# Three-stage transformer kernel: the seams between its stages reordered

### Which function is being tuned?

```python
x = layernorm(x + linear_attention(x))      # 32 heads, relu(q), relu(k), relu(v), then projection
x = layernorm(x + mixture(x))
x = layernorm(x + softmax_attention(x))     # one head of 256, biases on q, k and v
x = layernorm(x + latent_mixture(x))        # 8 small experts, top 2, and a shared MLP of 1024

def mixture(x):                             # x: 8192 rows
    w = softmax(x @ router_w.T + router_b)  # 8 experts, the last is a no-op
    top = the two largest of w per row
    for e in range(7):                      # at most 1024 rows each, the first ones by row number
        out[rows of e] += w[rows of e, e] * (relu(x[rows of e] @ experts_inter[e]) @ experts_out[e])
    out += x * w[:, 7] * (7 in top)
```

### What does the change do?

- First stage, last two batches: the routing of batch 6 comes after its successor's last projection; the norm of batch 7's rows, done on VectorE before, is done on GpSimd; the top two are found from the logits instead of from the softmax weights, and the gates are computed in a function of their own (`find_gates`) after the mask or after the slots; the weights of expert 0 are loaded during the last batch, into tiles that the first stage shares with the second.
- Second stage: `results` holds half an expert; the rows of batch 0 are loaded and scaled there, and during the last expert GpSimd gathers 16 tiles of results of the first six experts and VectorE adds them to batch 0. The q and k weights of the third stage are loaded there.
- Third stage: at the start only the seventh expert's results are gathered for batch 0, 8 indirect DMAs in place of 16, in two halves; the first two `q` products stand between the transposes of the two halves; TensorE gets 20 and 12 products of zeros (`keep_busy`) in its start.
- The zero rows behind the results are written for one more expert's length (1024 rows), since the early gather is pointed there for what it leaves to the late one.

```diff
+def keep_busy(pe, out, zeros, count):
+
+    for _ in range(count):
+        pe.matmul(out, zeros[:, 0:P], zeros[:], start=True, stop=True)
...
-            ("mixT", 0), ("mixT", 1), ("proj", 0), ("proj", 1), ("logitT", 0), ("ids", 0), ("proj", 2), ("proj", 3), ("x1T", 2), ("x1T", 3),
+            ("mixT", 0), ("mixT", 1), ("proj", 0), ("proj", 1), ("ids", 0), ("proj", 2), ("proj", 3), ("logitT", 0), ("x1T", 2), ("x1T", 3),
             ("inv", 0), ("slots", 0)]
-    TAIL = [("ln", 0), ("logit", 0), ("logit", 1), ("logitT", 0), ("norm", 0), ("norm", 1), ("ids", 0), ("slots", 0), ("inv", 0)]
+    TAIL = [("logit", 0), ("logit", 1), ("logitT", 0), ("norm", 0), ("norm", 1), ("ids", 0), ("slots", 0), ("inv", 0)]
...
+    SCALED, ROUTE_STEPS = 1, 1 + TOP_STEPS + 1
+    GATE_STEPS = 7
...
+            sp.wait_ge(xT_split, PIECES * BATCHES)
+            sp.dma_start(first_in[:], d["w_in"][0:C, :].rearrange("(a p) n -> p a n", p=P)).then_inc(win_in, 16)
+            sp.wait_ge(bank_full, number(BATCHES - 1, ("mixT", 1)) + CH)
+            sp.dma_start(first_out[:], d["w_out"][0:INTER, :].rearrange("(a p) n -> p a n", p=P)).then_inc(wout_in, 16)
...
+                if isinstance(i, int) and i == BATCHES - 1:
+                    pool.wait_ge(route_chain, ROUTE_STEPS * (i - 1) + SCALED)
...
+            scale_rows(BATCHES - 1)
...
-                v.tensor_tensor(logit[:], logit[:], across(row_m[:], EXPERTS), ALU.subtract).then_inc(logit_done, 1)
+                v.tensor_tensor(shifted[:], logit[:], across(row_m[:], EXPERTS), ALU.subtract).then_inc(logit_done, 1)
+                top_two(v, chain, first[:], second[:], logit[:], falling[:], (row_m[:], row_s[:]), row_m[:], (key0[:], key1[:]), found=True)
+
                 v.wait_ge(exp_done, i + 1)
+                chain.then(v.scalar_tensor_tensor, second[:], expd[:], 0.0, second[:], ALU.is_gt, ALU.mult)
+                if not (isinstance(i, int) and i == 0):
+                    v.wait_ge(slots_stored, 32 * i)
+                chain.wait()
+                v.tensor_tensor(mask[:], first[:], second[:], ALU.add).then_inc(mask_done, 1)
+                assert chain.n == ROUTE_STEPS, chain.n
+
+            def find_gates(i):
+
+                chain = Chain(v, gate_chain, i * GATE_STEPS)
+                v.wait_ge(mask_done, i + 1)
                 chain.step(v.tensor_reduce(row_s[:], expd[:], AX.X, ALU.add))
                 chain.then(v.reciprocal, row_s[:], row_s[:])
                 chain.then(v.tensor_tensor, weight[:], expd[:], across(row_s[:], EXPERTS), ALU.mult)
-                if not (isinstance(i, int) and i == 0):
-                    v.wait_ge(slots_stored, 32 * i)
-                top_two(v, chain, first[:], second[:], weight[:], falling[:], (gates[:, 0, :], gates[:, 1, :]), row_m[:], (key0[:], key1[:]))
-
-                chain.then(v.scalar_tensor_tensor, second[:], weight[:], 0.0, second[:], ALU.is_gt, ALU.mult)
-                chain.wait()
-                v.tensor_tensor(mask[:], first[:], second[:], ALU.add).then_inc(mask_done, 1)
-
-                v.wait_ge(mask_done, i + 1)
+                chain.then(v.scalar_tensor_tensor, key1[:], first[:], LOWEST, weight[:], ALU.mult, ALU.add)
+                chain.step(v.tensor_reduce(gates[:, 0, :], weight[:], AX.X, ALU.max))
                 chain.step(v.tensor_tensor(gates[:, 2, :], mask[:, :, REAL], weight[:, :, REAL], ALU.mult))
-                assert chain.n == ROUTE_STEPS, chain.n
+                chain.then(v.tensor_reduce, gates[:, 1, :], key1[:], AX.X, ALU.max)
+                assert chain.n == GATE_STEPS, chain.n
...
-                    elif kind == "ln" and isinstance(i, int) and i == BATCHES:
-                        chain = Chain(v, ln_chain, 0)
-                        v.wait_ge(stats_done, TILES * i)
-                        norm_scale(v, chain, stats[:], scale[:], shift[:], tmp[:])
...
+                        if not (isinstance(i, int) and i == BATCHES):
+                            find_gates(i - 1)
...
+                in_win = [k for k in range(len(pieces)) if k % len(places) < 2]
+                sp.wait_ge(later_split, in_win[-1] + 1)
+                for raw, name in wqk_raw[0:2]:
+                    sp.dma_start(raw, d[name].rearrange("(a p) n -> p a n", p=P)).then_inc(wqk_in, 16)
+                for raw, name in wqk_raw[2:4]:
+                    sp.dma_start(raw, d[name].partition_broadcast(P)).then_inc(wqk_in, 16)
...
-                                 results[:, bass.ts(h, HTILES), :]).then_inc(results_stored, 16)
-
-            load_in(0)
-            load_out(0)
...
+            sp.dma_start(pre[:], d["x1"][0:SEQ, :].rearrange("(t p) c -> p t c", p=P)).then_inc(first_in, 16)
...
+            pool.wait_ge(table_chain, TABLE_STEPS)
+            pool.wait_ge(bank_full, group(REAL - 2, OUT_B))
+            pool.wait_ge(results_stored, 32 * (REAL - 1))
+            for n in range(EARLY):
+                a, t = divmod(n, TILES)
+                if n >= HTILES:
+                    pool.wait_ge(early_added, n - HTILES + 1)
+                pool.indirect_dma_start(xs[:, HTILES + n % HTILES, :], None, d["ys"],
+                                        bass.IndirectOffsetOnAxis(ap=early_slots[:, a, t:t + 1], axis=0),
+                                        bounds_check=TRASH + P - 1, oob_is_err=False).then_inc(early_in[n % HTILES], 16)
...
+            for t in range(TILES):
+                last = act.activation(pre[:, t, :], pre[:, t, :], ACT.Copy, scale=first_gates[:, 2, t:t + 1])
+            last.then_inc(pre_kept, 1)
...
             def store_pairs(e, h, turn):
-                if not (isinstance(e, int) and e == 0):
-                    v.wait_ge(results_stored, 32 * e)
+                if not (isinstance(e, int) and e == 0 and h == 0):
+                    v.wait_ge(results_stored, 32 * e + 16 * h)
                 for j in range(HTILES // 2):
                     bank, n = turn.take()
                     v.wait_ge(bank_full, n + 1)
-                    t = HTILES * h + 2 * j
-                    v.tensor_copy(results[:, t:t + 2, :], ps[:, bank, :].rearrange("p (t c) -> p t c", c=C)).then_inc(bank_free, 1)
+                    v.tensor_copy(results[:, 2 * j:2 * j + 2, :], ps[:, bank, :].rearrange("p (t c) -> p t c", c=C)).then_inc(bank_free, 1)
+                    if isinstance(e, int) and e == REAL - 1 and h == 0:
+                        for n in range(HTILES // 2):
+                            add_early(2 * ICH - EARLY_SKIP + HTILES // 2 * j + n)
+
+            def find_late():
+
+                chain = Chain(v, table_chain, 0)
+                v.wait_ge(first_in, 48)
+                chain.step(v.tensor_copy(slot_f[:], first_slots[:].bitcast(I32)))
...
+                chain.step(v.tensor_tensor(nearest[:], late_f[:, 0, :], late_f[:, 1, :], ALU.min))
+                chain.then(v.tensor_scalar, late_slots[:], nearest[:], 0.0, None, ALU.add)
...
+            def add_early(n):
+
+                a, t = divmod(n, TILES)
+                if n == 0:
+                    v.wait_ge(pre_kept, 1)
+                v.wait_ge(early_in[n % HTILES], 16 * (n // HTILES + 1))
+                if a:
+                    v.wait_ge(early_added, n - TILES + 1)
+                v.scalar_tensor_tensor(pre[:, t, :], xs[:, HTILES + n % HTILES, :], first_gates[:, a, t:t + 1], pre[:, t, :], ALU.mult, ALU.add).then_inc(early_added, 1)
...
+                        if end and ICH * h + k >= EARLY_SKIP:
+                            add_early(ICH * h + k - EARLY_SKIP)
...
-            sp.dma_start(wqT_raw, d["wqT1"].rearrange("(a p) n -> p a n", p=P)).then_inc(wqk_in, 16)
-            sp.dma_start(wkT_raw, d["wkT1"].rearrange("(a p) n -> p a n", p=P)).then_inc(wqk_in, 16)
-            load_rows(0)
-            sp.dma_start(bq_row, d["bq"].partition_broadcast(P)).then_inc(biases_in, 16)
-            sp.dma_start(bk_row, d["bk"].partition_broadcast(P)).then_inc(biases_in, 16)
+            sp.wait_ge(results_stored, 32 * REAL)
...
+            def gather_late(h):
+
+                for t in range(HTILES * h, HTILES * (h + 1)):
+                    rows, arrived = rows_of(0, t)
+                    pool.indirect_dma_start(rows[:, 0, :], None, d["ys"],
+                                            bass.IndirectOffsetOnAxis(ap=late_slots[:, t:t + 1], axis=0),
+                                            bounds_check=TRASH + P - 1, oob_is_err=False).then_inc(arrived, 16)
+
+            pool.wait_ge(results_stored, 32 * REAL)
+            gather_late(0)
...
-            gather(0)
+            gather_late(1)
...
-            for h in range(HALVES):
-                keep(0, h)
             act.wait_ge(wqk_full, 1)
             act.activation(wqk_hi[:], ps[:, 4:6, 0:C], ACT.Copy).then_inc(wqk_hi_done, 1)
             act.activation(wv_hi[:, :, C:WIDE], ps[:, 4:6, C:WIDE], ACT.Copy).then_inc(wqk_hi_done, 1)
-            for t in range(TILES):
+            for t in range(HTILES):
                 norm_x2(0, t)
```

(92 more changed lines are left out.)

90 lines of the change are left out of this document (52 added, 38 removed).

### Where does the old version spend its time?

One profiled execution on the slowest core, in us unless ns is written; L12 is line 12 of the kernel. 1 busy time (PEld: TensorE's weight loads), 2 busy tenths in 40 slices (PEclk: granted clock), 3 DMA queues, 4 the chain that ended last, 5 costly groups with the idle time before them and its releaser, 6 DMA issues.

```text
span 1985.5 us, 35384 instructions
## 1 busy us (share of the span) xinstructions
PE 1850.5 (93%) x11696; PEld 1619.0 (82%) x11728; DVE 1359.2 (68%) x3178; ACT 872.3 (44%) x1623; POOL 846.6 (43%) x1144
## 2 busy tenths in 40 slices
PE   7999998399999986999999999999999999999996
PEld 6888887288888975878878878878878878878885
DVE  5688887644444436876886786786786786786664
ACT  4445554323333334355445445445445445444443
POOL 4267777531111013265265255255255256255054
PEclk9999999599999987999999999999999999999998
DMA  3111221322233232121112112112112113111011
GB/s 133 65 64 64 85 86 44 107 72 88 89 96 100 81 111 62 33 71 59 43 60 70 43 51 80 40 47 86 38 49 87 38 49 86 36 52 54 11 43 65
DMA packets 81004, 130.98 MB, mean 66 GB/s; under 512 B 11200, under 2 KB 62016, under 8 KB 80736
## 3 DMA queue, kind: packets, MB, share of 16 engines
q1 hardware_dynamic: 71984, 104.96, 15.7%
q0 software_dynamic: 8880, 24.26, 5.1%
HBM read 104.52 MB, written 24.67 MB: 65 GB/s over the span
## 4 chain that ended last, share of the span: by engine, by line
PE 44%; DVE 6%; issue 5%; POOL 4%; ACT 3%; POOLq 0%; DVEq 0%; DMA 0%; ACTq 0%
PE c_ps L118 10%; PE c_ps L120 9%; PE c_ps L119 9%; PE c_ps L127 3%; PE c_ps L128 3%; PE c_ps L129 3%; PE c_ps L1924 2%; PE c_ps L1985 2%; PE c_ps L1987 1%; PE c_ps L1986 1%; POOL c_pool_tmp L97 1%; ACT c_x L1526 1%; DVE c_place L1755 1%; DVE c_tmp L97 1%; DVE c_shared_place L1842 1%
## 5 line engine op out<-in xcount | busy, mean ns | idle before, releaser
L1465 POOL TENSOR_TENSOR c_place<-c_shared_place,c_place 128x512 fp32r<-128x512 f32 x256 | 326.0, 1301 | 195.0 <-ACT c_place L1642 109.9
L1456 POOL DMA_INDIRECT c_gathered<-expert_results,c_slots x112 | 112.4, 1004 | 326.7 <-DVE c_pre L1691 303.2
L1842 DVE SCALAR_TENSOR_TENSOR c_shared_place<-c_ps,c_shared_place 128x512 f32<-128x512 f32 x256 | 170.4, 683 | 48.8 <-ACT c_shared_place L1634 48.6
L118 PE MATMUL c_ps<-c_place 128*128 128x256 f32 (+1 forms) x520 | 149.2, 287 | 16.6 <-DVE c_place L1860 9.8
L127 PE MATMUL c_ps<-c_downT_hi,c_place 128*128 128x256 f32 x512 | 149.8, 293 | 8.9 <-POOL c_place L1465 8.9
L1642 ACT ACTIVATE c_place<-c_shared_place 128x512 fp32r<-128x512 f32 x128 | 80.3, 630 | 171.6 <-DVE c_shared_place L1842 170.6
L120 PE MATMUL c_ps<-c_place 128*128 128x256 f32 (+1 forms) x520 | 147.9, 284 | 0.0
L119 PE MATMUL c_ps<-c_place 128*128 128x256 f32 (+1 forms) x520 | 147.8, 284 | 0.0
L1021 POOL DMA_INDIRECT b_xs<-x_rows,expert_tokens x56 | 57.8, 1032 | 204.8 <-PE b_ps L1153 143.6
L128 PE MATMUL c_ps<-c_downT_lo,c_place 128*128 128x256 f32 x512 | 142.6, 278 | 0.0
L129 PE MATMUL c_ps<-c_downT_hi,c_place 128*128 128x256 f32 x512 | 142.4, 278 | 0.0
(11 more groups left out here) (404 smaller groups left out, 6106.6 us busy)
## 6 DMA issues: line engine op xcount, KB each, us to landing
c_x2T<-score_rows SPq DMA_DIRECT2D x64, 512.0 KB, 5.3
a_xT_raw<-xT SPq DMA_DIRECT2D x8, 1024.0 KB, 6.4
a_x_rows<-x SPq DMA_DIRECT2D x8, 1024.0 KB, 5.6
x_rows<-a_x SPq DMA_DIRECT2D x8, 1024.0 KB, 4.4
c_pre<-x_rows SPq DMA_DIRECT2D x8, 1024.0 KB
out<-c_x SPq DMA_DIRECT2D x16, 512.0 KB, 3.0
b_win_raw<-w_in SPq DMA_DIRECT2D x7, 1024.0 KB, 5.8
b_wout_raw<-w_out SPq DMA_DIRECT2D x7, 1024.0 KB
```

What stands on the lines that cost most here:

```text
L118: pe.matmul(out, lh, rh, start=(j == 0), stop=False)
L1456: pool.indirect_dma_start(rows[:, a, :], None, d["ys"], bass.IndirectOffsetOnAxis(ap=slots[:, a, t:t + 1], axis=0), bounds_check=TRASH + P ...
L1465: pool.tensor_tensor(hid_lo[:, place, :], square[:, place % RING, :], f32(hid_hi[:, place, :]), ALU.subtract).then_inc(hid_split, 1)
L1842: v.scalar_tensor_tensor(square[:, place % RING, :], ps[:, s_bank(unit, k - lag), :], 0.0, factor, ALU.max, ALU.mult).then_inc(s_free, 1)
```

### How fast was the old version?

| what | value |
|---|---|
| median time of 3 runs | 1983.21 us (1981.7 to 1983.69) |
| profiled execution | 1987.34 us, its span 1985.5 us |
| mean granted clock of TensorE | 0.974 |
| PE busy | 1850.5 us, 93% of the span |
| DVE busy | 1359.2 us, 68% |
| ACT busy | 872.3 us, 44% |
| POOL busy | 846.6 us, 43% |

### What happened to the run time?

Change in run time: -0.45%.

The changed kernel takes 1973.68 us (median of 6 runs, 1972.49 to 1973.88) against 1982.45 us before (6 runs, 1980.52 to 1983.69). The ratio is 0.9955, with a 95% interval of 0.9946 to 0.9965. That is 8.8 us off the time, about half of the 16.5 us forecast. The profiled execution of the change took 1973.6 us.

The account below looks back on a forecast made before the run. TensorE, busy 93% of the span, was taken to bound the kernel inside the stages; the change acts on the two seams. 12 + 5.5 - 1 = 16.5 us gave 1966.7 us, with 8 chances in 10 for 1961 to 1974 us.

Parts of the forecast that it names:

- The sign: Whole kernel: faster by over 0.2% with chance 0.94; within 0.2% 0.03, slower by over 0.2% 0.03.
- the two seams: Passages from first to second and second to third stage, where TensorE waits for other engines; 5.5 and 12 us gained.
- What bounds the kernel: Inside the stages TensorE, busy 93% of the span, bounds the kernel; the change leaves those products as they are.
- a slow way: Last expert: slow early gathers block VectorE, which holds TensorE's banks; above some 20 us of stall, about 1990 us.
- First seam: First stage's end into the second: 3.5 us from the last batches' routing, 2 from weights loaded ahead; 5.5 us.
- Second seam: Last expert into the third stage: fewer late gathers, in halves, bring the third q product near 760, not 772; 12 us.
- Zeros: Third stage's start: products of zeros fit in waits and may keep the clock up; 0 to 2 us.
- Early additions in the last expert: VectorE gets 16 additions of about 0.5 us and waits for gathers; TensorE has eight banks of slack; 1 us charged.

### Why was the prediction half right?

The sign, the range (1961 to 1974 us) and the two seams held. The size was twice too large: 16.5 us forecast, 8.8 measured (1982.45 to 1973.68 us). The seams and what lies before them gave 16.3 us in the traces, near the forecast, and the batch loop behind them took 5.5 back.

- **What bounds the kernel.** The prediction said that the change leaves the products inside the stages as they are and acts on the two seams. This is the step that failed. The batch loop of the third stage has the same instructions before and after, but takes 151.3 us per batch in place of 150.5, measured between stores six batches apart. Of a lead of 16.3 us that the changed kernel has at its third q product (768.42 us in the kernel before, profiled a second time, 752.11 after), 10.8 us are left at the end of the span. (The other 2 us down to 8.8 are for the most part that execution of before, which took 1984.15 us, 1.7 above its median.) No term of the sum stood for these 5.5 us, and they are the main cause of the miss. Nor did the forecast of a slow way name it; that one was stalls in the last expert, which did not come.
- **What slows the loop.** Two things, of which one is explained. TensorE's transposes of the second half of x3, the rows behind the attention, wait 1.5 us per batch for their norm in place of 0.8. The norm waits for a chain of short GpSimd operations, and two that take 0.48 us together before take 0.94 us after. They run while VectorE adds gathered rows, an operation with two inputs in SBUF. With these additions held back until the chain had ended, the operations of it behind the 1.05 us of its power took 0.20 us each and the wait fell to 0.2 us; but the additions then met GpSimd's long operations and took up to 1.4 us each in place of 0.5, and the kernel 1988.25 us. So the two engines stopping each other is shown, in both directions. The Trainium skill, "SBUF — State Buffer", section "SBUF: two separate sides", says that VectorE and GpSimd share one pair of SBUF ports, which the one that starts first holds for a whole instruction, VectorE among others with two inputs in SBUF where the GpSimd operation reads SBUF. The traces here agree on the blocking (0.20 and 0.47 us alone, up to 0.67 and 1.42 us where they meet). They do not show the order: in the changed kernel the held GpSimd operation is recorded as starting 0.13 us ahead of the addition (1431.86 and 1431.99 us), and it ends 0.07 us behind the addition's end.
- **What the blocking costs** is less than the wait suggests, since some of it is won back at TensorE's next product that waits for GpSimd. With the first stage alone changed, four of six batches had the stretched chain and took 150.8 us on average, and the two without it 150.5; with all but the first stage changed it was 151.4 and 151.0. That makes 0.3 to 0.4 us of the 0.8 per batch. The other 0.5 us come with the new second and third stages, stretched chain or not. The granted clock is 1.00 there too, and they are spread over the batch in small shifts. What causes them stays open.
- **What decides whether the chain is stretched** stays open too. It is not one thing that is fixed in the program: with either half of the change alone it was stretched in four of six batches of one execution and not in two, and in the first batch of the stage it was stretched in the kernel before as well. With nothing changed but the places of four tiles, or with tiles 512 bytes further on, it was as in the kernel before (0.48 us, 150.5 us per batch, 1981.4 and 1981.5 us against 1981.7); the other tiles that the change moves were not tried. A written element meant to move the additions by 0.1 us left their start where it was and made a batch 0.6 us longer. Starts of the two engines' operations that agree to 0.01 us had different outcomes, so the trace cannot tell what decides.
- **First seam, 5.5 us forecast.** The size held, by two errors that nearly cancel: the first expert product starts 4.9 us sooner than in the first trace of before (395.35 to 390.41) and 6.2 sooner than in the second (396.60). The forecast let only 3.5 us of the 4.5 saved in the last batch's routing reach the stage's end, since GpSimd's marking of batch 6 ends late, and gave 2 us to the weights loaded ahead. Before, the stage's last inversion waited 3.1 us for ScalarE's operation on batch 7 and not for this marking, and it ended 4.5 us sooner after (380.2 to 375.8 us). From there to the transposes of the gathered rows it took 11.7 us before and 11.2 after, so the weights loaded ahead brought 0.5 us and not 2. Other transfers took their place: SyncE now issues 1 MB of batch 0's rows at 377.6 us and 1 MB of expert 1's weights at 380.9 us (at 391.3 before). That these hold up the gathers was not tried. With the first stage alone changed the kernel took 1978.42 us, 3.8 us less; its batches took 0.2 us longer.
- **Second seam, 12 us forecast.** It was too high by about a quarter of the forecast: from the last expert's first store to the third q product there are 52.7 us before and 43.4 after, 9.3 us less. The first q product came at 742.5 us, where the forecast less the sooner start makes it 740.5: VectorE did the second half's additions before it split the first half's rows. The third came at 752.1 in place of 749.5 by the same measure, with TensorE's 12 products of zeros ahead of the second half's transposes. Without them the transposes started 2.7 us sooner and the third product 2.0, but it and the next ones ran at half clock, and only 0.6 us was left of it. With the second and third stages alone changed the kernel took 1978.64 us, 3.6 us less: its trace gains 9 us at the seam and loses some 5 in the loop.
- **Zeros, 0 to 2 us.** Behind the first lot of 20 the transposes took 1.09 us at full clock (1.97 at half before), but the granted clock was back at half when the wait of 3.0 us behind them ended, and the first q products ran at it (0.43 us apart). Behind the second lot of 12 the clock stood at full through a wait of 1.6 us, where without it the clock fell in one of 2.2 us; but the lot stood on the path, and the two nearly cancel. A kernel without the first lot was not run, so its worth is not known.
- **Early additions in the last expert, 1 us charged.** They cost nothing that the traces show: from the first store of the sixth expert to that of the seventh there are 46.4 us before and after.

### What carries over to other kernels?

Price a change at the seams also by what the steady loop does afterwards: here eight batches took back 5.5 of 16.3 us, and instructions that are left as they are didn't keep their time. Compare the batches of one execution with each other: where an operation goes two ways in them, they price it without another kernel. Where VectorE's operations with two SBUF inputs run beside a GpSimd chain on the critical path, look at the spread of the short operations' durations (0.20 or 0.44 to 0.67 us). Holding VectorE back made it worse here; moving the chain to where VectorE reads from PSUM was not tried. Profile the kernel before the change twice before reading a difference of a few microseconds from one trace.

### What did the runs show of the hardware?

- One profiled execution of before showed idle times of TensorE in the expert loop with no releaser, 47.7 us per expert; the second trace of the same kernel and those of all the changed ones showed 46.6 us.
- A short GpSimd operation that takes 0.20 us took 0.67 us beside an addition of VectorE with two inputs in SBUF, and with relative starts that agree to 0.02 us it ran through in some batches of an execution and was held in others.
- One written element of VectorE per batch, taking 0.06 us, together with its one-element tile made each batch 0.6 us longer and the kernel 1977.1 us in place of 1973.7.
- TensorE's granted clock fell to half within a wait of 2.2 us and at the end of one of 3.0 us (0.94 in its last half microsecond, 0.50 in the next), and stood at full through one of 1.6 us. In the kernel without the second lot of zeros it stood at full through the same wait of 3.0 us and fell 0.9 us into the products behind it.
